# Collecting stage of a graph network: node places counted back from the middle tile of a triple, built in the order tile 0, 2, 1

## What was changed

The base of a triple becomes the first node of its second (middle) tile minus `BEHIND` = 11, in place of the first node of its first tile. The windows become 12, 12 and 17 places wide: 0 to 11, 11 to 22 and 15 to 31. All 32 places, 512 columns, are in use, so nothing is left over to be zeroed. The high part of tile 0 now covers the places 0 to 14 (240 columns) and tile 2, which follows it, the places 15 to 31 (272 columns). The two together write every column once, tile 1 (192 columns) and then the low parts (192, 272, 192) add to them. The base can be negative for the first triple, so `group_low` gets a lower limit of 0.

```diff
-OFFSETS = ((0, 13), (4, 21), (11, 30))
+BEHIND = 11
+OFFSETS = ((0, BEHIND + 1), (BEHIND, BEHIND + 12), (BEHIND + 4, 32))
...
-                    nc.vector.tensor_copy(firsts[:, :], triple_rows[:, :, 0]).then_inc(ends_got, 1)
+                    nc.vector.tensor_scalar(firsts[:, :], triple_rows[:, :, P], float(-BEHIND), None, ALU.add
+                                            ).then_inc(ends_got, 1)
...
-                    then(nc.vector.tensor_scalar(group_low[:, :], group_first[:, :], float(N - P), None, ALU.min))
+                    then(nc.vector.tensor_scalar(group_low[:, :], group_first[:, :], float(N - P), 0.0, ALU.min,
+                                                 ALU.max))
...
-        widths = [R * (high - low) for low, high in OFFSETS]
-        whole = R * OFFSETS[-1][1]
-        hot_at = [0, whole, whole + widths[1]]
+        FILL = (0, 2, 1)
+        low_cols = [slice(R * low, R * high) for low, high in OFFSETS]
+        high_cols = [slice(0, R * OFFSETS[2][0]), low_cols[1], low_cols[2]]
+        widths = [cols.stop - cols.start for cols in high_cols]
+        hot_at = [0, widths[0], widths[0] + widths[1]]
...
-            return tile[:, :, :, 32 * w:32 * w + SPAN]
+            return tile[:, :, :, SPAN * w:SPAN * w + SPAN]
...
-            for u in range(2):
-                nc.vector.memset(hot[u][:, widths[0]:whole].bitcast(F32), 0.0).then_inc(zeroed, 1)
-                for s in (s_hi, s_lo):
-                    for w in range(4):
-                        nc.vector.memset(s[u][:, :, :, 32 * w + SPAN:32 * w + 32].bitcast(F32), 0.0).then_inc(zeroed, 1)
...
-                    low, high = OFFSETS[t]
-                    nc.vector.tensor_scalar(hot[u][:, hot_at[t]:hot_at[t] + widths[t]], iota_wide[:, R * low:R * high],
+                    nc.vector.tensor_scalar(hot[u][:, hot_at[t]:hot_at[t] + widths[t]], iota_wide[:, high_cols[t]],
                                             column(key_list, 3 * q + t), None, ALU.is_equal)
...
-                for t in range(3):
-                    low, high = OFFSETS[t]
-                    for n, h in enumerate((h_hi, h_lo)):
-                        width = whole if t == 0 and n == 0 else widths[t]
+                for h, cols_of in ((h_hi, high_cols), (h_lo, low_cols)):
+                    for t in FILL:
+                        cols = cols_of[t]
                         for c in range(C):
-                            last = nc.tensor.matmul(s_ps[u][:, c, R * low:R * low + width], h[u][:, t, c * P:(c + 1) * P],
-                                                    hot[u][:, hot_at[t]:hot_at[t] + width],
-                                                    start=t == 0 and n == 0, stop=t == 2 and n == 1)
+                            last = nc.tensor.matmul(s_ps[u][:, c, cols], h[u][:, t, c * P:(c + 1) * P],
+                                                    hot[u][:, hot_at[t]:hot_at[t] + cols.stop - cols.start],
+                                                    start=t == 0 and h is h_hi, stop=t == FILL[-1] and h is h_lo)
```

More of the change, by code:

```diff
@@ L1605, in collect @@
         out_done = [sem(f"out_done{u}") for u in range(2)]
-        zeroed = sem("zeroed")
         chosen_got, logit_got, gate_got, scale_got = sem("chosen_got"), sem("logit_got"), sem("gate_got"), sem("scale_got")
@@ L1613, in collect @@
         SPAN = OFFSETS[-1][1]
-        ZEROED = 18
+        assert SPAN == 32
         def column(tiles, t):
@@ L1739, in finish @@
                                                ).then_inc(result_got, 1)
-            dve.wait_ge(zeroed, ZEROED)
             choose(0)
@@ L1793, in take_sums @@
                 nc.scalar.copy(sums[:, :], sum_ps[g % 2][:, 0:D]).then_inc(sums_got, 1)
-            act.wait_ge(zeroed, ZEROED)
             gates(0)
```

## The program it belongs to

```
h = max(layernorm(x), 0)
all_msg = einsum('nf,rfo->rno', h, weight)                 # 16 relations
gate = sigmoid(einsum('nf,rf->rn', h, gate_weight)[rel_type, src])
msg = all_msg[rel_type, src] * norm * gate
x = x + max(segment_sum(msg, dst, 12500), 0)
```

## Baseline

| | us |
|---|---|
| median of 3 timed runs | 5501.84 |
| their range | 5500.15 to 5502.97 |
| span of the profiled execution | 6265.5 |
| time of the profiled execution beside its span | not given |
| first part: up to the first matmul of the collecting stage | 3075.74 |
| collecting stage, from there to 6257 | 3181.26 |

### Its profile

One profiled execution on the slowest core, in us unless ns is written; L12 is line 12 of the kernel. 1 busy time (PEld: TensorE's weight loads), 2 busy tenths in 40 slices (PEclk: granted clock), 3 DMA queues, 4 the chain that ended last, 5 costly groups with the idle time before them and its releaser, 6 DMA issues.

```text
span 6265.5 us, 91210 instructions
## 1 busy us (share of the span) xinstructions
PE 5250.5 (84%) x30939; PEld 4587.7 (73%) x30939; DVE 4338.0 (69%) x8544; ACT 2916.6 (47%) x6143; POOL 3269.5 (52%) x3453
## 2 busy tenths in 40 slices
PE   7578778888887887767598999998999999989998
PEld 5466666666666666646588888888888888888888
DVE  7577777777777777767665666666666666666665
ACT  6455555545555555536443444443444444444443
POOL 0266666666666666622454455545555554555552
PEclk9777888787778778879899999999999999999999
DMA  7676767666676767656433333323333332333331
GB/s 237 202 217 209 217 210 217 212 212 214 210 217 209 218 209 216 213 156 197 146 88 85 85 86 86 87 82 86 86 88 85 85 88 84 88 85 86 88 87 55
DMA packets 405003, 912.06 MB, mean 146 GB/s; under 512 B 74887, under 2 KB 210536, under 8 KB 404258
## 3 DMA queue, kind: packets, MB, share of 16 engines
q0 software_dynamic: 214032, 672.86, 37.1%
q1 hardware_dynamic: 190502, 233.30, 11.5%
HBM read 806.08 MB, written 99.79 MB: 145 GB/s over the span
## 4 chain that ended last, share of the span: by engine, by line
PE 33%; another core or an unknown queue 7%; DVE 5%; issue 4%; ACT 3%; POOL 0%; DMA 0%; DVEq 0%; ACTq 0%; POOLq 0%
PE product_ps L1837 18%; PE s_ps L1824 13%; ACT hc_hi L1775 2%; DVE hc_lo L1717 2%; DVE s_lo L1725 2%; PE sum_ps_c L1848 1%; PE sum_ps_c L1852 1%; ACT s_hi L1782 1%; DVE hot L1712 1%; DVE picked L1696 0%; DVE logit L1700 0%; DVE chosen L1692 0%; ACT gate L1767 0%; DVE scale L1704 0%
## 5 line engine op out<-in xcount | busy, mean ns | idle before, releaser
L1670 POOL DMA_INDIRECT h_in<-h_rows,src_list x1661 | 1603.6, 965 | 1554.2 <-DVE hc_lo L1717 1117.1
L845 POOL DMA_INDIRECT kvg<-kv_rows,src_idx x1661 | 1579.5, 951 | 1010.6 <-issue 486.7
L1725 DVE TENSOR_TENSOR s_lo<-s_ps,s_hi 128x960 fp32r<-128x960 f32 x554 | 638.1, 1152 | 1042.6 <-ACT s_hi L1782 1003.5
L1837 PE MATMUL product_ps<-w_lo,s_hi 128*128 128x256 f32 x4448 | 1259.2, 283 | 53.9 <-issue 52.6
L1837 PE MATMUL product_ps<-w_hi,s_lo 128*128 128x256 f32 x4448 | 1257.4, 283 | 44.1 <-issue 42.0
L1837 PE MATMUL product_ps<-w_hi,s_hi 128*128 128x256 f32 x4448 | 1260.5, 283 | 40.1 <-issue 38.7
L1782 ACT CAST s_hi<-s_ps 128x960 fp32r<-128x960 f32 x554 | 533.7, 963 | 1339.4 <-remote 1179.8
L1046 PE MATMUL sum_ps<-kvg,onehot 128*128 128x264 f32 x3322 | 1038.9, 485 | 132.2 <-issue 75.3
L1046 PEld LDWEIGHTS sum_ps<-kvg,onehot 128*128 128x128 f32 x3322 | 808.3, 248 | 345.0 <-issue 160.7
L1824 PE MATMUL s_ps<-hot,hc_hi 128*128 128x480 f32 (+2 forms) x3324 | 891.2, 349 | 99.9 <-DVE hc_lo L1717 60.7
L1837 PEld LDWEIGHTS product_ps<-w_hi,s_lo 128*128 128x128 f32 x4448 | 839.9, 189 | 65.7 <-issue 64.3
(11 more groups left out here) (245 smaller groups left out, 6661.3 us busy)
## 6 DMA issues: line engine op xcount, KB each, us to landing
local_wide<-local_rows SPq DMA_DIRECT2D x119, 448.0 KB
kvg<-kv_rows,src_idx POOLq DMA_INDIRECT x1661
h_in<-h_rows,src_list POOLq DMA_INDIRECT x1661
kv_rows<-kv_two SPq DMA_DIRECT2D x48, 512.0 KB
x_in<-x_rows SPq DMA_DIRECT2D x139, 128.0 KB
out_rows<-x_in SPq DMA_DIRECT2D x139, 128.0 KB
agg_rows<-sums SPq DMA_DIRECT2D x119, 132.0 KB
hT_win<-hT_rows SPq DMA_DIRECT2D x119, 128.0 KB
```

The lines of the kernel that those rows point to most:

```text
L845: pool.indirect_dma_start(out=kv[u][:, t, 0:2 * D], out_offset=None, in_=kv_rows, in_offset=bass.IndirectOffsetOnAxis(ap=src_idx[:, i, t:t ...
L1670: pool.indirect_dma_start(out=h_in[:, q % HRING, t % 3, :], out_offset=None, in_=h_rows, in_offset=bass.IndirectOffsetOnAxis(ap=column(src ...
L1725: nc.vector.tensor_tensor(split(s_lo[v], w), built(s_ps[u]), split(s_hi[v], w).bitcast(F32), ALU.subtract).then_inc(s_lo_got, 1)
L1837: last = nc.tensor.matmul(o_ps[g % 2][0:rows, 0:D], s[v][:, c, rel, 0:rows], weights[:, c, rel, :], start=rel == 0 and c == 0 and n == 0, ...
```

## Timing with the edit

The edit saved 3.2% of the run time.

The changed kernel takes 5326.98 us (median of 4 runs, 5325.82 to 5327.40) against 5501.91 us before: 175 us less, a ratio of 0.9679 with a 95% interval of 0.9666 to 0.9693. The forecast was 5287 us in a range of 5250 to 5355: the right side and inside the range, with a saving that was forecast 40 us too large.

A forecast was written before the change was run, and what follows sets the result against it. The prediction took PE alone to bound the collecting stage, at 19.24 us a group; 960 fewer columns a triple save 215 us, other parts about nothing: 5501.84 − 215 = 5287 us, range 5250 to 5355 us.

The forecast's parts named there:

- the reading of the first profile: Collecting stage: the profiled 6265.5 us included 507 us of excess that timed runs were taken to lack almost wholly.
- undisturbed groups: Collecting stage: groups of four triples without PE's waits and bursts, 19.24 us each, PE alone setting the pace.
- the disturbance stays in the timed runs: Collecting stage: something counting instructions holds PE and eats the saving; 5502 us or about half the saving; chance 0.07.
- it does not do what it says: Behind the stage: nodes outside the new places make the general path run; slower, chance 0.01.
- The columns: PE's builds: 960 fewer columns a triple at 0.000404 us each, 0.388 us a triple, 215 us saved.
- The loads' rival: PE's builds: weight loads set the pace of short matmuls, 0.105 us each; 5314 us; chance 0.15.
- the slope: PE's builds: matmul price falls linearly with columns, 0.000404 us each, also down to 192; 5287 us; chance 0.70.
- DVE, ACT and the chain: Collecting stage: DVE 14.7 and ACT 9.8 us a group stay covered; scales reach the first build with 0.43 us spare.
- the chain's rival: Head of each group: costlier evictions make scales late, each further 0.5 us costing 70 us; 5357 us; chance 0.04.
- the slower one with the clock: Head of each group: a late chain idles PE and its clock falls, 484 us lost; 5771 us; chance 0.03.
- Gathers, memsets, lists: POOL's gathers, 15.2 us a group, stay covered; removing 18 memsets saves at most 1.8 us; list changes at most 1 us.

The follow-up runs named there:

- second profile: The kernel before, unchanged, profiled once more: it spans 5505.6 us, with 19.24 us a group.

## Afterwards

### Why the prediction was right, and where its size was off

**The bound, and the reading of the first profile: right.** The prediction took the undisturbed groups for the timed ones, 139 of 19.24 us, although the profiled execution did otherwise. The second profile shows just these groups from end to end. The rival "the disturbance stays in the timed runs" is out. So is the rival "it does not do what it says": in after the stage ends at 5316.50 of 5325.0 us, with no general path behind it.

**The columns: the failed step.** The term of the sum that was mis-sized is the price of a matmul of 192 columns. The prediction drew the line from 480 to 208 columns on to 192 and took 0.0985 us. It measured 0.11 us, since a matmul of so few columns costs its load. Six such matmuls a triple make 6 × 0.0115 × 554 = 38 us of the 40 us that the forecast was too fast; the pairs of 240 and 272 columns came out some 0.005 us below the line. With all prices from the starts of loads, as means over the stage, a build is 2 × 0.113 + 4 × 0.126 + 6 × 0.111 = 1.40 us against the forecast's 1.33, which is 35 us over 554 triples at 0.064 us each. Part of it shows in the build (1.37 us, forecast 1.33) and the rest just behind, where the first matmul of the transform waits for the loads to catch up (2.90 us against 2.87). The zero columns were the larger part (128 of the 175 us in the run without them, which also cuts 32 columns of tile 2's high part), because there a matmul of 480 columns was cut; what the windows cut between 208 and 192 columns was below the load and brought nothing. The line had a second fault: its lower end, the row of 208 columns, was already at the load's price, so its slope was too flat. Freed from their loads, 192 columns cost 0.09 us, not 0.0985.

**The loads' rival: this is how it went.** The account that had a chance of 0.70, the slope, did not come about; the measured time lies in the range because the range was drawn to hold this rival too. It stood at 5314 us with a chance of 0.15; its price, 0.105 us from the 208-column row, was a little low against the 0.11 us of a load. The Trainium skill, in "TensorE: Matmul & The Clock Gate", section "LDWEIGHTS (loading the stationary operand)", says that a load's time goes with its columns; by its formula 128 columns take 107 ns, an estimate. The runs agree, by the distance of the loads' starts: 0.11 us for 128 columns whether the matmul sends 128, 192 or 208, and at most 0.09 for loads of 64. The prediction set that rule aside because 105 ns lay too near; by it, it had 182 us saved, the measured saving being 175.

**DVE, ACT and the chain: right.** DVE takes 14.81 us a group (forecast 14.7) and ACT 9.61 (9.8 at most). The chain leaves 0.54 us where 0.43 was forecast (PE comes less early than forecast), and in after's list of waits from 2900 to 5300 us PE does not appear. Neither the chain's rival nor the slower one with the clock came about: the granted clock of the stage is 1.00.

**Gathers, memsets, lists: right.** POOL is busy for 11.35 of the 17.95 us, and the first parts of the two kernels, lists included, are 3 us apart.

### What to carry to other kernels

Before a matmul is made narrower, find what its weight load costs: below the width that covers it (here 208 columns are still below), columns are free, and only fewer or smaller loads help. Read that price from the starts of the loads, not of the matmuls, in the trace that you already have, and do not extend a line of prices below the shortest one seen. When an edit brings a few tenths of a per cent that nothing explains, look at what else it moved in memory.

### What the runs showed of the hardware that was not expected

The pace of 24 matmuls that no edit touched depends on where tiles lie in SBUF. With `s_hi` and `s_lo` moved by 128 bytes a partition, the transform behind a build takes 2.87 in place of 2.90 us; moved by 256, the group is back at 17.93 us. It is worth 23 us in after and 15 in before.

Which of the moved tiles counts was not tried by a run, but the traces narrow it. The transform reads `s_hi` and `s_lo`, and neither the second one-hot tile nor the small tiles. Its matmuls start 119.8 ns apart in after and 118.1 in the run with 16 unused columns, as means over the stage. Where DVE, which writes the one-hot tiles, is idle, it is 120.1 and 118.2; where ACT is idle, 119.7 and 117.9. So neither engine's traffic is needed for it. What the reads of `s_hi` and `s_lo` meet, PE's own reading of `w_hi` and `w_lo` or the gathers' writing, stays open. In before the pace goes from 119.9 to 118.3 ns with the 16 columns, as much as in after.
